# Two single-tile units of the second batch with folded FFN input mixing, and new engine orders

**Profiler page.** One profiled execution on the slowest core, in us unless ns is written; L12 is line 12 of the kernel. 1 busy time (PEld: TensorE's weight loads), 2 busy tenths in 40 slices (PEclk: granted clock), 3 DMA queues, 4 the chain that ended last, 5 costly groups with the idle time before them and its releaser, 6 DMA issues.

```text
span 118.3 us, 3198 instructions; the slowest of 8 cores (116.4 to 118.3 us)
## 1 busy us (share of the span) xinstructions
PE 111.0 (94%) x1116; PEld 62.3 (53%) x1116; DVE 84.1 (71%) x340; ACT 88.4 (75%) x152; POOL 24.9 (21%) x40
## 2 busy tenths in 40 slices
PE   5999999999999999799997999999999998999980
PEld 2345762643633433343353364474577896678740
DVE  2657998522096298777177896979799999998940
ACT  4224995999999998799986898799466883595610
POOL 4263301800000004200060204002203164243300
PEclk9999995999999999999999999999999999999999
DMA  2791611063730000000000000000000000000140
GB/s 64 190 176 67 220 48 51 0 222 86 184 90 3 6 0 0 6 0 0 6 0 0 3 6 0 6 0 0 6 0 0 0 3 6 3 0 0 47 136 14
DMA packets 4852, 4.86 MB, mean 41 GB/s; under 512 B 480, under 2 KB 4576, under 8 KB 4832
## 3 DMA queue, kind: packets, MB, share of 16 engines
q1 hardware_dynamic: 4832, 4.62, 14.4%
HBM read 2.78 MB, written 1.84 MB: 39 GB/s over the span
## 4 chain that ended last, share of the span: by engine, by line
issue 38%; PE 31%; DVE 16%; POOL 6%; ACT 4%; DMA 2%; DVEq 0%; POOLq 0%
PE banks L787 4%; DVE xn L608 4%; PE banks L680 3%; PE banks L768 3%; POOL v_aug L616 3%; ACT e_buf L1031 3%; PE banks L696 2%; POOL rstd L601 2%; PE banks L817 2%; PE banks L832 2%; PE banks L839 2%; PE banks L891 2%; DMA x_all<-x 2%; DVE prob L1315 2%; DVE stats L1056 2%
## 5 line engine op out<-in xcount | busy, mean ns | idle before, releaser
L1031 ACT ACTIVATE e_buf<-banks 128x1024 f32<-128x1024 f32 x64 | 61.2, 1042 | 6.8 <-PE banks L768 6.5
L787 PE MATMUL banks<-e_buf,v_aug 128*32 128x256 f32 x512 | 34.9, 386 | 0.0
L601 POOL TENSOR_TENSOR rstd<-mean_var,minus_half 128x2 f32<-128x2 f32 (+2 forms) x18 | 12.5, 693 | 77.1 <-DVE mean_var L1063 77.1
L768 PE MATMUL banks<-q,k 32*128 32x256 f16 x256 | 21.4, 277 | 0.4 <-ACT e_buf L1031 0.3
L787 PEld LDWEIGHTS banks<-e_buf,v_aug 128*32 128x32 f32 x512 | 13.0, 109 | 12.5 <-issue 6.7
L768 PEld LDWEIGHTS banks<-q,k 32*128 32x128 f16 x256 | 6.9, 93 | 18.4 <-ACT e_buf L1031 10.9
L608 DVE TENSOR_SCALAR xn<-x_all,mean_var,rstd 128x128 f32<-128x128 f32 x32 | 12.6, 430 | 3.5 <-POOL rstd L601 3.5
L680 PE MATMUL banks<-ident,xn 128*128 128x128 f32 x32 | 7.4, 307 | 2.3 <-DVE xn L608 1.5
L1214 DVE COPY u_sb<-banks 128x512 f32<-128x512 f32 x8 | 5.4, 679 | 5.6 <-PE banks L787 5.6
L1056 DVE BATCH_NORM_STATS2 stats<-x_all 128x6 f32<-128x128 f32 x32 | 7.8, 283 | 1.1 <-DMA x_all<-x 0.9
L680 PEld LDWEIGHTS banks<-ident,xn 128*128 128x128 f32 x32 | 4.0, 150 | 5.5 <-issue 3.3
(11 more groups left out here) (151 smaller groups left out, 179.0 us busy)
## 6 DMA issues: line engine op xcount, KB each, us to landing
k<-halves_dram SPq DMA_DIRECT2D x5, 128.0 KB, 3.0
q<-halves_dram SPq DMA_DIRECT2D x5, 128.0 KB, 3.1
halves_dram<-hi SPq DMA_DIRECT2D x2, 256.0 KB, 2.3
halves_dram<-lo SPq DMA_DIRECT2D x2, 256.0 KB, 2.7
rest_in<-w_rest SPq DMA_DIRECT2D x1, 448.5 KB, 6.1
out<-x_all SPq DMA_DIRECT2D x3, 128.0 KB, 2.0
x_all<-x SPq DMA_DIRECT2D x2, 128.0 KB, 2.8
x_all<-x SPq DMA_DIRECT2D x1, 256.0 KB, 5.2
```

What stands on the lines that cost most here:

```text
L601: nc.gpsimd.tensor_tensor(rstd[:, N.i, b, tiles], mean_var[:, N.i, b, tiles, 1], minus_half[:, 0:len(ts)], ALU.pow).then_inc(N.pow_ready, 1)
L768: last = nc.tensor.matmul(s_buf[pair][:, h, r * u.width:(r + 1) * u.width], k16[own, u.b, q, (kt0 + r) * P:(kt0 + r + 1) * P], q16[own, u. ...
L787: last = nc.tensor.matmul(to[32 * h:32 * h + 32, at * u.width:(at + 1) * u.width], v_aug[:, u.b, kt, q * HQ + h, :], e_buf[:, n % E_BUFS, ...
L1031: nc.scalar.activation(e_buf[:, n % E_BUFS, 2 * pair:2 * pair + 2, :], s_buf[pair], ACT.Exp, scale=SCALE_A / SPLIT ** 2).then_inc(HA.exp_d ...
```

**Starting point.**

| | before |
|---|---|
| median of 3 runs | 120.08 us (119.95 to 120.56) |
| the profiled execution | 120.23 us |
| its span, slowest core (core 3) | 118.3 us |
| spans of the other cores | 116.4 to 117.6 us |
| granted TensorE clock, core 3 | 0.986 |
| TensorE busy | 111.0 us, 94% |
| VectorE busy | 84.1 us, 71% |
| ScalarE busy | 88.4 us, 75% |
| GpSimd busy | 24.9 us, 21% |

**Reference program.**

```python
x = x + attn_a(layernorm(x))   # 16 heads; scores where the hash bits differ get -10000
x = x + ffn(layernorm(x))
x = x + attn_b(layernorm(x))   # causal, one head
x = x + ffn(layernorm(x))

def ffn(x):
    x_prev = concat([zeros, x[:, :-1, :]], axis=1)
    xr = mu_r * x + (1 - mu_r) * x_prev
    xk = mu_k * x + (1 - mu_k) * x_prev
    r = sigmoid(xr @ W_r.T)
    return r * (square(relu(xk @ W_k.T)) @ W_v.T)
```

**Patch.** In the list of units the last but one unit (tile 2 of batch 1) has folded mixing in both FFNs, as the last one had before. Its f_step and f_mix are gone from VectorE's list, and its f_k and f_r take two products each instead of one. The lists of all four engines are in a new order, and some steps have moved to another engine: in the last stages sq of F2.0, relu of F2.2 and relu of F2.3 to VectorE, add of F2.0 to VectorE, add of F1.3 and F2.3 to GpSimd; earlier relu of F1.0 and F1.2, xt of F1.2 and cq of unit 0 to ScalarE, cv of unit 0 to VectorE, sq of F1.2 to GpSimd. The number of fill steps is the same; before, eight of them stand behind the last product (f_v of F2.4), now five.

```diff
-REST = [(0, 0, 2, ()), (0, 2, 2, ()), (1, 0, 2, ()), (1, 2, 1, ()), (1, 3, 1, ("F1", "F2"))]
+REST = [(0, 0, 2, ()), (0, 2, 2, ()), (1, 0, 2, ()), (1, 2, 1, ("F1","F2")), (1, 3, 1, ("F1","F2"))]
...
-pv:30.1 pv:31.0 pv:31.1 c_pturn:0.0 c_turn:1 c_score:0.1 fill:3 comb:7 c_q:1 c_v:1 c_turn:2 c_pv:0.0 c_score:1.2 c_q:2
-c_pturn:0.1 c_score:1.3 c_v:2 fill:4 f_turn:F1.3 c_pv:0.1 c_pturn:1.2 c_score:2.0 f_turn:F1.4 c_score:2.1 f_k:F1.3
-f_r:F1.3 f_k:F1.4 c_pturn:1.3 evac:7 f_v:F1.3 f_r:F1.4 f_v:F1.4 c_pv:1.2 c_pturn:2.0 c_pturn:2.1 f_turn:F2.0 store:3
-c_pv:1.3 c_turn:3 c_pv:2.0 c_pv:2.1 c_q:3 c_v:3 c_turn:4 c_score:3.2 c_q:4 c_v:4 f_r:F2.0 c_score:4.3 c_pturn:3.2
-f_k:F2.0 f_turn:F2.1 c_pv:3.2 f_turn:F2.2 c_pturn:4.3 f_v:F2.0 f_k:F2.1 c_pv:4.3 f_k:F2.2 f_r:F2.1 f_turn:F2.3 f_r:F2.2
-f_v:F2.1 f_v:F2.2 f_turn:F2.4 f_k:F2.3 f_r:F2.3 f_k:F2.4 f_v:F2.3 f_r:F2.4 f_v:F2.4 store:4 fill:5 fill:6 fill:7 fill:8
-fill:9 fill:10 fill:11 fill:12
...
+pv:30.0 pv:30.1 pv:31.0 pv:31.1 c_score:0.1 c_turn:1 store:4 c_turn:2 comb:7 c_pturn:0.0 c_q:1 c_v:1 fill:4 c_v:2
+c_score:1.2 c_pturn:0.1 evac:7 c_pv:0.0 c_score:1.3 c_q:2 f_turn:F1.3 c_pv:0.1 c_pturn:1.2 f_k:F1.3 f_turn:F1.4
+f_r:F1.3 c_score:2.0 f_k:F1.4 f_v:F1.3 c_score:2.1 f_r:F1.4 c_pturn:1.3 f_v:F1.4 c_pv:1.2 c_pv:1.3 c_pturn:2.0
+f_turn:F2.0 c_turn:3 c_turn:4 c_pturn:2.1 c_v:3 c_q:3 c_pv:2.0 c_pv:2.1 c_q:4 c_score:3.2 c_v:4 f_turn:F2.1 fill:5
+c_score:4.3 f_r:F2.0 c_pturn:3.2 f_k:F2.0 fill:6 f_k:F2.1 c_pv:3.2 f_turn:F2.2 c_pturn:4.3 f_v:F2.0 f_r:F2.1 c_pv:4.3
+f_k:F2.2 f_turn:F2.3 f_v:F2.1 f_r:F2.2 f_r:F2.3 f_k:F2.3 f_turn:F2.4 f_v:F2.2 f_k:F2.4 f_v:F2.3 f_r:F2.4 fill:7
+f_v:F2.4 fill:8 fill:9 fill:10 fill:11 fill:12
...
-add:F1.2 c_score:0.0 c_norm:2 comb_rec:6 comb_ctx:6 c_xn:1 c_aggr:2 comb_add:6 c_xn:2 c_rec:0.0 evac:7 pt:0.0
-c_score:0.1 comb:7 c_rec:0.1 comb_total:7 comb_rec:7 c_bias:1 comb_ctx:7 c_pv:0.0 comb_add:7 f_norm:F1.3 f_norm:F1.4
-f_aggr:F1.3 c_score:1.2 f_aggr:F1.4 f_xn:F1.3 c_score:1.3 f_xn:F1.4 f_step:F1.3 c_pv:0.1 f_mix:F1.3 c_bias:2
-f_norm:F2.0 c_score:2.0 f_aggr:F2.0 c_score:2.1 f_v:F1.3 c_rec:1.2 add:F1.3 f_xn:F2.0 c_norm:3 c_rec:1.3 c_aggr:3
-c_rec:2.0 f_v:F1.4 c_pv:1.2 c_rec:2.1 add:F1.4 c_xn:3 c_norm:4 f_step:F2.0 c_aggr:4 c_pv:1.3 c_pv:2.0 f_norm:F2.1
-c_xn:4 f_aggr:F2.1 f_mix:F2.0 c_bias:3 c_pv:2.1 c_score:3.2 f_norm:F2.2 f_xn:F2.1 c_bias:4 c_rec:3.2 f_aggr:F2.2
-c_score:4.3 f_xn:F2.2 f_step:F2.1 c_pv:3.2 f_mix:F2.1 f_norm:F2.3 f_step:F2.2 c_rec:4.3 f_aggr:F2.3 f_mix:F2.2 c_pv:4.3
-f_xn:F2.3 f_norm:F2.4 f_aggr:F2.4 f_v:F2.0 f_step:F2.3 f_xn:F2.4 f_mix:F2.3 f_v:F2.1 add:F2.1 f_v:F2.2 add:F2.2
-f_v:F2.3 add:F2.3 f_v:F2.4 add:F2.4
...
+comb_ctx:7 pt:0.0 comb_add:7 c_bias:1 f_norm:F1.3 f_norm:F1.4 f_aggr:F1.3 c_score:1.2 f_aggr:F1.4 f_xn:F1.3 c_score:1.3
+c_rec:0.1 c_rec:1.2 f_xn:F1.4 c_pv:0.0 c_pv:0.1 f_norm:F2.0 f_aggr:F2.0 c_rec:1.3 c_bias:2 c_score:2.0 f_v:F1.3
+f_xn:F2.0 c_score:2.1 c_norm:3 f_v:F1.4 c_aggr:3 add:F1.4 c_rec:2.0 c_norm:4 c_aggr:4 c_rec:2.1 c_xn:3 c_pv:1.2
+c_pv:1.3 c_xn:4 f_norm:F2.1 f_step:F2.0 f_aggr:F2.1 f_mix:F2.0 c_pv:2.0 c_pv:2.1 f_xn:F2.1 f_norm:F2.2 c_bias:3
+c_score:3.2 f_step:F2.1 f_aggr:F2.2 f_mix:F2.1 c_bias:4 c_score:4.3 f_xn:F2.2 c_rec:3.2 sq:F2.0 c_rec:4.3 c_pv:3.2
+f_norm:F2.3 f_step:F2.2 f_aggr:F2.3 f_mix:F2.2 f_xn:F2.3 c_pv:4.3 f_v:F2.0 f_norm:F2.4 f_aggr:F2.4 relu:F2.2 add:F2.0
+f_xn:F2.4 f_v:F2.1 relu:F2.3 add:F2.1 f_v:F2.2 add:F2.2 f_v:F2.3 f_v:F2.4 add:F2.4
...
-pair:22.0 pair:22.1 pair:23.0 f_r:F1.0 pair:23.1 pair:24.0 pair:24.1 pair:25.0 pair:25.1 sq:F1.1 f_r:F1.1 pair:26.0
-pair:26.1 pair:27.0 pair:27.1 pair:28.0 pair:28.1 pair:29.0 cv:0 pair:29.1 pair:30.0 f_r:F1.2 pair:30.1 pair:31.0
-pair:31.1 c_score:0.0 cx:1 c_score:0.1 cq:1 cv:1 cx:2 cq:2 pt:0.1 c_score:1.2 cv:2 xt:F1.3 pt:1.2 xt:F1.4 c_score:1.3
-relu:F1.3 f_r:F1.3 sq:F1.3 relu:F1.4 c_score:2.0 sq:F1.4 pt:1.3 f_r:F1.4 c_score:2.1 pt:2.0 pt:2.1 xt:F2.0 cx:3 cq:3
-cv:3 cx:4 cq:4 cv:4 c_score:3.2 f_r:F2.0 pt:3.2 relu:F2.0 xt:F2.1 c_score:4.3 sq:F2.0 xt:F2.2 pt:4.3 relu:F2.1 sq:F2.1
-relu:F2.2 xt:F2.3 sq:F2.2 f_r:F2.1 f_r:F2.2 xt:F2.4 relu:F2.3 sq:F2.3 f_r:F2.3 relu:F2.4 sq:F2.4 f_r:F2.4
+pair:22.0 pair:22.1 relu:F1.0 pair:23.0 pair:23.1 f_r:F1.0 pair:24.0 pair:24.1 pair:25.0 pair:25.1 pair:26.0 pair:26.1
+pair:27.0 pair:27.1 sq:F1.1 f_r:F1.1 pair:28.0 pair:28.1 xt:F1.2 pair:29.0 pair:29.1 cq:0 relu:F1.2 pair:30.0 pair:30.1
+f_r:F1.2 pair:31.0 pair:31.1 c_score:0.0 cx:1 cx:2 cq:1 cv:1 c_score:0.1 cv:2 pt:0.1 c_score:1.2 xt:F1.3 cq:2
+c_score:1.3 relu:F1.3 xt:F1.4 sq:F1.3 pt:1.2 f_r:F1.3 relu:F1.4 sq:F1.4 c_score:2.0 f_r:F1.4 pt:1.3 c_score:2.1 pt:2.0
+xt:F2.0 cx:3 cx:4 pt:2.1 cq:3 cq:4 cv:3 cv:4 xt:F2.1 c_score:3.2 pt:3.2 f_r:F2.0 relu:F2.0 c_score:4.3 xt:F2.2 pt:4.3
+relu:F2.1 sq:F2.1 xt:F2.3 f_r:F2.1 sq:F2.2 f_r:F2.2 xt:F2.4 f_r:F2.3 sq:F2.3 relu:F2.4 sq:F2.4 f_r:F2.4
...
-pre_norm:0 pre_xn:0 pre_norm:1 pre_turn:0 pre_xn:1 pre_proj:0 hash_weights pads pre_norm:2 pre_bits:0 v_bias:0
-f_norm:F1.0 pre_bits:1 f_norm:F1.1 v_bias:1 c_norm:0 f_norm:F1.2 c_xn:0 c_norm:1 c_norm:2 f_norm:F1.3 f_norm:F1.4
-f_norm:F2.0 c_xn:1 c_norm:3 c_xn:2 c_norm:4 f_norm:F2.1 f_norm:F2.2 c_xn:3 c_xn:4 f_norm:F2.3 f_norm:F2.4 add:F2.0
+pre_norm:0 pre_xn:0 pre_norm:1 pre_turn:0 pre_xn:1 pre_proj:0 hash_weights pads v_bias:0 pre_norm:2 v_bias:1 pre_bits:0
+pre_bits:1 f_norm:F1.0 f_norm:F1.1 f_norm:F1.2 c_norm:0 sq:F1.2 c_xn:0 c_norm:1 c_norm:2 f_norm:F1.3 f_norm:F1.4 c_xn:1
+f_norm:F2.0 add:F1.3 c_xn:2 c_norm:3 c_norm:4 f_norm:F2.1 f_norm:F2.2 c_xn:3 f_norm:F2.3 c_xn:4 f_norm:F2.4 add:F2.3
```

More of the change, by code:

```diff
@@ L136 @@
-fill:9 fill:10 fill:11 fill:12
+pre_v:0 pre_sel:1 pair:0.0 pair:0.1 pre_n2:0 pre_sel:2 pair:1.0 pre_long:0 pair:1.1 pre_turn:2 pre_len:0 pair:2.0
+pre_sel:3 pair:2.1 pre_proj:2 c_form pair:3.0 pair:3.1 pv:0.0 pv:0.1 pair:4.0 pv:1.0 pair:4.1 pv:1.1 pv:2.0 pv:2.1
+pair:5.0 pair:5.1 pv:3.0 pv:3.1 pv:4.0 pair:6.0 pv:4.1 pair:6.1 pv:5.0 pair:7.0 evac:0 pv:5.1 pv:6.0 pair:7.1 pair:8.0
+evac:1 pre_n2:1 pair:8.1 pv:6.1 pair:9.0 pv:7.0 pair:9.1 pv:7.1 pair:10.0 store:0 comb:0 pre_long:1 pair:10.1 pv:8.0
@@ new lines @@
+pair:11.0 comb:1 pair:11.1 pv:8.1 pv:9.0 pair:12.0 pre_len:1 pair:12.1 pv:9.1 pv:10.0 pair:13.0 pv:10.1 pair:13.1
+pre_v:1 pair:14.0 pair:14.1 pv:11.0 pv:11.1 pv:12.0 pv:12.1 pair:15.0 pair:15.1 pv:13.0 store:1 fill:3 comb:2 pair:16.0
+pv:13.1 pv:14.0 pair:16.1 pair:17.0 pv:14.1 pv:15.0 pv:15.1 pair:17.1 pv:16.0 pair:18.0 pv:16.1 pair:18.1 pv:17.0
+pair:19.0 evac:2 pv:17.1 pair:19.1 f_turn:F1.0 comb:3 pair:20.0 pv:18.0 pair:20.1 pv:18.1 pair:21.0 evac:3 pv:19.0
+pv:19.1 pair:21.1 pair:22.0 evac:4 pv:20.0 pv:20.1 pair:22.1 f_k:F1.0 comb:4 f_r:F1.0 pair:23.0 pair:23.1 evac:5
@@ new lines @@
+store:2 pv:21.0 pv:21.1 pv:22.0 pv:22.1 pair:24.0 store:3 pair:24.1 pv:23.0 pv:23.1 pair:25.0 f_turn:F1.1 f_v:F1.0
+pair:25.1 comb:5 pair:26.0 f_k:F1.1 f_r:F1.1 pair:26.1 pv:24.0 pv:24.1 pair:27.0 pair:27.1 pv:25.0 evac:6 pv:25.1
+pv:26.0 pv:26.1 pair:28.0 pair:28.1 pv:27.0 pv:27.1 c_turn:0 f_v:F1.1 f_turn:F1.2 pair:29.0 pair:29.1 pv:28.0 c_q:0
+comb:6 f_k:F1.2 pair:30.0 pair:30.1 c_v:0 f_r:F1.2 f_v:F1.2 c_score:0.0 pair:31.0 pair:31.1 pv:28.1 pv:29.0 pv:29.1
+pv:30.0 pv:30.1 pv:31.0 pv:31.1 c_score:0.1 c_turn:1 store:4 c_turn:2 comb:7 c_pturn:0.0 c_q:1 c_v:1 fill:4 c_v:2
@@ L154 @@
-c_xn:4 f_aggr:F2.1 f_mix:F2.0 c_bias:3 c_pv:2.1 c_score:3.2 f_norm:F2.2 f_xn:F2.1 c_bias:4 c_rec:3.2 f_aggr:F2.2
-c_score:4.3 f_xn:F2.2 f_step:F2.1 c_pv:3.2 f_mix:F2.1 f_norm:F2.3 f_step:F2.2 c_rec:4.3 f_aggr:F2.3 f_mix:F2.2 c_pv:4.3
-f_xn:F2.3 f_norm:F2.4 f_aggr:F2.4 f_v:F2.0 f_step:F2.3 f_xn:F2.4 f_mix:F2.3 f_v:F2.1 add:F2.1 f_v:F2.2 add:F2.2
-f_v:F2.3 add:F2.3 f_v:F2.4 add:F2.4
+pre_norm:0 pre_xn:0 pre_norm:1 pre_turn:0 pre_xn:1 pre_proj:0 pre_turn:1 hash_sums hash_weights pre_sel:0 pre_proj:1
@@ new lines @@
+pre_v:0 pre_norm:2 pre_sel:1 pre_dot:0 pre_n2:0 pre_xn:2 pre_long:0 pre_sel:2 pre_len:0 pre_turn:2 pre_bits:0 pre_sel:3
+pre_proj:2 c_form pre_n2:1 evac:0 evac:1 comb:0 pre_long:1 fold comb_total:0 comb_rec:0 comb_ctx:0 comb_add:0 comb:1
+pre_len:1 comb_total:1 pre_v:1 comb_rec:1 evac:2 comb_ctx:1 pre_dot:1 comb_add:1 comb:2 pre_bits:1 comb_total:2
+f_norm:F1.0 f_aggr:F1.0 evac:3 comb_rec:2 f_xn:F1.0 comb_ctx:2 xt:F1.0 comb_add:2 f_step:F1.0 comb:3 evac:4 f_mix:F1.0
+comb_total:3 comb_rec:3 comb_ctx:3 comb_add:3 comb:4 f_norm:F1.1 comb_total:4 f_aggr:F1.1 comb_rec:4 comb_ctx:4 sq:F1.0
@@ new lines @@
+f_xn:F1.1 comb_add:4 evac:5 xt:F1.1 f_step:F1.1 f_mix:F1.1 f_v:F1.0 comb:5 comb_total:5 add:F1.0 comb_rec:5 c_norm:0
+comb_ctx:5 relu:F1.1 comb_add:5 f_norm:F1.2 f_aggr:F1.2 c_aggr:0 c_xn:0 f_xn:F1.2 evac:6 f_v:F1.1 cx:0 f_step:F1.2
+f_mix:F1.2 add:F1.1 c_norm:1 comb:6 cv:0 comb_total:6 c_bias:0 comb_rec:6 c_aggr:1 f_v:F1.2 add:F1.2 c_xn:1 c_norm:2
+c_aggr:2 c_score:0.0 comb_ctx:6 comb_add:6 c_xn:2 evac:7 c_score:0.1 comb:7 comb_total:7 c_rec:0.0 comb_rec:7
+comb_ctx:7 pt:0.0 comb_add:7 c_bias:1 f_norm:F1.3 f_norm:F1.4 f_aggr:F1.3 c_score:1.2 f_aggr:F1.4 f_xn:F1.3 c_score:1.3
@@ L158 @@
```

(6 more changed lines are left out.)

**Effect.** Slower: a run takes 1.6% more time than it did.

| | before | after |
|---|---|---|
| median | 120.02 us (119.83 to 120.56, 4 runs) | 121.97 us (121.48 to 122.05, 4 runs) |
| ratio, 95% interval | | 1.0159, 1.0108 to 1.0211 |
| the profiled execution | 120.23 us | 122.05 us |
| spans of the cores | 116.4 to 118.3 us | 117.6 to 120.2 us |
| mean granted TensorE clock of the cores | 0.986 on one, 0.999 or 1.000 on seven | 0.953 to 0.967 on all eight |

The account below looks back on a forecast made before the run. It took the tail's chain as the bound, through VectorE to about 98 us, then TensorE. Terms of -0.98, +0.44 and perhaps -0.1 us were carried as about -0.4, giving 119.6 us, range 118.0 to 121.4.

Parts of the forecast that it names:

- The change acts in the tail.: Behind the first stage's last exponential, where TensorE and VectorE are both close to full; removed 1.95 us VectorE, added 0.88 us products.
- -0.98 us for the mixing taken off VectorE's part of the chain: First FFN: removing the one-tile unit's difference and two mixed inputs shortens the chain, which runs through VectorE, by 0.98 us.
- +0.44 us for each pair of added products: Two more one-tile products per FFN at 0.22 us each; counted as +0.44 us in the second FFN, where TensorE carries the chain.
- The sum: Over the tail, first FFN's saving, second FFN's added products and shorter waits together: about -0.4 us, giving 119.6 us.
- -0.1 us: Second FFN: perhaps 0.1 us gained from shorter waits ahead of the unit's products.
- The other side, 121.4 us, by TensorE full in the tail: Whole tail: VectorE's saving buys nothing, 0.88 us products and 0.44 us fills paid in full; chance of slower 0.35.
- What the later orders are worth: New orders, not summed; their effect on the middle, where TensorE and ScalarE alternate as limit, a microsecond either way.

**Why the prediction was wrong.**

The main cause: the kernel became slower (121.97 against 120.02 us, ratio 1.0159) because with the new order of the first 16 to 20 us TensorE's granted clock fell to 0.5 of full speed, 1.2 GHz, for about 10 us on most cores (21 of 32 had a mean clock of 0.957 or less). In the four runs after the change not one of 32 core spans had a mean clock of 0.99; before, 98 of 112 did. With the old order of the first part put back and all else of the change kept, the kernel took 117.9 us, 1.7% less than before (0.9793 to 0.9858). With six more fill products (nobody reads their result) in the new front it took 119.22 us, although TensorE had more to do. With GpSimd's bias add moved later, three cores of one execution kept the clock and had spans of 114.0 to 114.3 us, and five lost it and had 117.9 to 118.6: the fall costs 3.8 us by the end of the last exponential (80.9 and 84.7 us), and nothing later gives it back. The first exponential of the first stage starts later in the new order too (12.5 us in place of 10.5), but those three cores started theirs at 12.1 us and were still the earliest of all to end the last one.

Point by point:

- **"The change acts in the tail."** This step failed. The prediction compared only the last 30 us and gave the rest of the new orders a width of a microsecond either way. The tail, from the last exponential to VectorE's end, was 30.0 us before and 29.95 after. All of the loss lies ahead of it: the last exponential ended at 82.4 us before and at 86.0 after, medians of the eight cores. The new lists differ already in the first 16 us: pre_v:0 and pre_sel:1, two steps that prepare the first stage, stand ahead of its first scores (pair:0.0) in TensorE's list, and the bias add of batch 1 ahead of the hash bits in GpSimd's. The profile before had a warning: PEclk stood at 0.53 from 18 to 21 us on core 3, the slowest core, and at 1.00 on core 1, whose span was 0.9 us shorter. That short fall isn't all that made core 3 the slowest, as its first exponential was also 1.1 us later (11.6 and 10.5 us), but it shows that the clock can fall in this front, and a change of the front had to be priced with that.
- **-0.98 us for the mixing taken off VectorE's part of the chain.** The durations were right and the worth was not. With the fold alone in the old kernel the time was 120.1 us, ratio 1.0018 (0.9995 to 1.0041). The chain did run through VectorE in the first FFN's part, but TensorE was right behind it: the freed time came back as VectorE's waits for TensorE's product, 2.0 us in the tail of core 7, 1.0 of them in the first FFN, where VectorE's only gap in the kernel before is one of 0.2 us.
- **+0.44 us for each pair of added products.** The full price doesn't show either: the fold alone, products and saving together, lengthened the tail by 0.2 us, where the forecast had -0.98 and +0.44.
- **The sum.** Its terms, -0.98, +0.44 and -0.1 us, make -0.64 us and not the -0.4 that was carried on. From 120.08 us that would be 119.4 in place of 119.6, further from what was measured.
- **The other side, 121.4 us, by TensorE full in the tail.** Its number came near the measured 121.97, and that was luck. Half of its reasoning held, as VectorE's saving bought nothing with the fold alone. The price did not: the kernel with the old front put back has the same products and the same fills in the tail, and at 117.9 us is the fastest timed.
- **What the later orders are worth, which was left open.** With the old front the last exponential ends 0.9 us earlier than before (81.5 and 82.4 us), and from VectorE's end to the end of the span it takes 3.8 us in place of 4.6. Both are gains of the order behind the front, as the fold alone has neither (82.6 and 4.5 us). Putting the mixing steps of the unit back into that order made it 121.64 us, with TensorE waiting 1.9 us for one mixed input; with the steps in those places the order needs the fold, which a sum of busy times can't show.

What opens the gaps is partly shown. On core 1 TensorE was busy for 1.53 of the 2 us from 14 to 16 us after, with 13 instructions, and for 2.00 before, with 24, and then waited 0.81 us for a 16x16 operation of VectorE that took 1.22 us in place of 0.16, while GpSimd's bias add of batch 1 ran from 16.03 to 17.30 us. Moving that add later brought the operation back to 0.16 us and the clock back on 23 of 40 cores, so the wait is a part of the trigger and not the whole: on core 3 of the kernel after, the clock had fallen before it. The Trainium skill, "SBUF — State Buffer", section Who interferes with whom, says that a VectorE instruction with two inputs in SBUF contends with a GpSimd instruction that reads SBUF, that the shared port pair is an exclusive lock, and that the order of issue decides who blocks. The trace agrees: the VectorE operation reads two tiles in SBUF, began 0.08 us after the add and ended 0.03 us behind it. With the clock held by fills, moving the add changed the last exponential by 0.1 us only (81.8 and 81.7), so the hold was dear through the clock and cheap by itself; the timed difference, 119.22 and 118.47 us, is larger, and how much of it is the stores at the end is open.

The Trainium skill, "TensorE: Matmul & The Clock Gate", section Part 1, says that "the default state is throttled, and activity releases the throttle", with two rates, 1.2 and 2.4 GHz. The rows agree: in the profiled executions the clock is 1.00 or 0.50 in every stretch that a fall or rise doesn't cut, and six products with no use kept its mean at 0.99 or more on 38 of 40 cores. The same page of the Trainium skill, section Terms, puts the penalty at about the throttled time times one half, at half rate. On core 0 of the run with the late bias add the mean clock of 0.954 over 118.4 us comes to 10.9 us at the half rate, so that rule of the Trainium skill would give an estimate of 5.4 us. The measured 3.8 us decides; from 16 to 26 us ScalarE was busy for 9.87 of the 10 us on a core that kept the clock, so TensorE was not the only limit there.

Left open: what exactly makes the clock fall. Idle time of TensorE alone does not sort the cores. With the late bias add, cores 3 and 0 had the same two waits, of 0.3 and 0.2 us, and TensorE busy for 1.64 and 1.57 of the 2 us from 14 to 16, and one kept the clock while the other lost it. In the kernel before, core 3 lost the clock at about 17.4 us although TensorE was busy for 8.28 of the 8.30 us up to 17.3. With the old front put back, seven of eight cores had TensorE idle for 1.0 to 1.3 of the 4 us from 16 to 20 and kept the clock at 1.00, while the eighth lost it there, with TensorE busy for 1.97 of the 2 us from 14 to 16. Ends of products are modelled, so a busy time may hide waits. What is shown is that the old order, and the fills, kept the clock on most cores. Whether the 1.95 us of VectorE would be worth something in a third order wasn't tried.

**What to carry to other kernels.**

A reordering is priced by where each engine waits along the whole span, not by the stage that the change is named for; the granted clock of every core, before and after, is looked at first. If one core of the kernel before has already lost TensorE's clock in a stretch (here 0.986 in place of 1.000, on the core with the longest span), every change ahead of that stretch is judged by what it leaves of TensorE's work there, and a few fill products there (here six, and the changed kernel became 2.75 us faster) are the cheap test. An operation of VectorE that takes seven times its usual length is read beside GpSimd's timeline before anything else.

**What was not expected of the hardware.**

- The clock fell behind single waits of at most 0.81 us. On core 0 of the run with the late bias add none from 12 us on was over 0.3 us, and the clock stayed at half rate for about 10 us although TensorE was busy for 10.00 of the 10 us from 16 to 26.
- The fall is not the same on all cores of one execution: five lost the clock and three kept it, with the same program and waits alike up to it.
- The granted clock reads 1.00 early in the execution while the products are still slow. From 7.6 to 9.4 us, core 3 of the kernel before started successive products 0.43 us apart, those of 512 columns 0.63 us long, and core 1 started the same ones 0.22 us apart, 0.38 long; its first exponential came 1.1 us earlier (10.5 and 11.6 us). The first line is the stretch on core 3 with its PEclk of 1.00; then the products of core 3 and of core 1.

```profile
7.00:9.40 2.40, 2.40 (x8) 1.15 (x8) 1.01 (x3) 0.91 (x2) 1.82 (x2) 1.00 0.92 195
...
7.63 0.63 PE L1495 MATMUL banks<-warm 128*128 128x512 bf16 x1
8.05 0.63 PE L696 MATMUL banks<-warm 128*128 128x512 bf16 x1
...
8.91 0.63 PE L686 MATMUL banks<-warm 128*128 128x512 bf16 x1
```

```profile
7.91 0.38 PE L696 MATMUL banks<-warm 128*128 128x512 bf16 x1 [0.69 <-issue]
...
8.35 0.38 PE L686 MATMUL banks<-warm 128*128 128x512 bf16 x1
```
